# Contracting 128 rows, not 32, in the bias matmuls of a mixture-of-experts layer

### What does this kernel compute?

```python
# slots: b=16, e=16 experts, s=64 slots, d=256;  Wg, Wu: (16, 256, 512);  Wd: (16, 512, 256)
slots = einsum('bnd,bnes->besd', x, dispatch)
gate  = gelu(einsum('besd,edf->besf', slots, Wg) + bg[None, :, None, :])
up    = einsum('besd,edf->besf', slots, Wu) + bu[None, :, None, :]
eout  = einsum('besf,efo->beso', gate * up, Wd) + bd[None, :, None, :]
out   = einsum('bns,bso->bno', combine, eout.reshape(b, e * s, d))
```

### Which lines change?

`bias_rows` and `pick` get 128 partitions. GpSimd clears all of `bias_rows` near the start, and the rows 32 to 127 stay zero; the low and high bias rows are written to the first 32 as before. Both matmuls that use them contract 128 rows.

```diff
-    bias_rows = sb("bias_rows", [2 * E, 2, F], F32R)
-    pick, pick_f32 = sb("pick", [2 * E, E], F32R), sb("pick_f32", [2 * E, E])
+    bias_rows = sb("bias_rows", [P, 2, F], F32R)
+    pick, pick_f32 = sb("pick", [P, E], F32R), sb("pick_f32", [P, E])
...
+    s_zero = sem("bias_rows_cleared")
...
-                pe.matmul(bank(free), pick[:, 0:1].to_broadcast([2 * E, R]), bias_rows[:, 0, :], start=True, stop=True)
+                pe.matmul(bank(free), pick[:, 0:1].to_broadcast([P, R]), bias_rows[:, 0, :], start=True, stop=True)
...
-            pe.matmul(dst, pick[:, e:e + 1].to_broadcast([2 * E, R]), bias_rows[:, w, :], start=True, stop=False)
+            pe.matmul(dst, pick[:, e:e + 1].to_broadcast([P, R]), bias_rows[:, w, :], start=True, stop=False)
...
         pool.memset(pick_f32[:], 0.0)
+        pool.memset(raw(bias_rows[:]), 0.0).then_inc(s_zero, 1)
...
-            pool.tensor_tensor(bias_rows[:], raw(bias_rounded), bias_in, ALU.add).then_inc(s_bias, 1)
+            pool.wait_ge(s_zero, 1)
+            pool.tensor_tensor(bias_rows[0:2 * E], raw(bias_rounded), bias_in, ALU.add).then_inc(s_bias, 1)
```

### Where does the old version spend its time?

The page is one execution under the profiler, slowest core; times in us unless marked ns, Lnnn a source line. Parts: engine busy times, 40 slices in busy tenths (PEclk is TensorE's granted clock), DMA queues, the critical chain, the costliest instruction groups (busy, mean ns, idle before and its releaser), DMA issues.

```text
span 227.6 us, 3688 instructions; the slowest of 8 cores (223.6 to 227.6 us)
## 1 busy us (share of the span) xinstructions
PE 188.7 (83%) x1000; PEld 148.2 (65%) x1000; DVE 155.1 (68%) x250; ACT 135.0 (59%) x260; POOL 103.8 (46%) x76
## 2 busy tenths in 40 slices
PE   3065699986998768889998959599999999999961
PEld 2055697765887756556766737477777877777751
DVE  0047659999876847889647559994777777776332
ACT  0072245872758534669789469666767777776321
POOL 2028902563652466500945519923665545456200
PEclk9999589997699967999799999999999999999997
DMA  4986540000000530000084899899787587700001
GB/s 120 253 218 183 166 154 1 1 1 0 3 0 3 172 106 0 1 3 0 0 243 149 220 330 329 257 302 313 262 270 256 169 268 248 274 0 0 0 3 40
DMA packets 21543, 30.27 MB, mean 133 GB/s; under 512 B 1722, under 2 KB 12250, under 8 KB 21524
## 3 DMA queue, kind: packets, MB, share of 16 engines
q1 hardware_dynamic: 21252, 29.51, 41.2%
q10 hardware_dynamic: 272, 0.52, 0.9%
HBM read 29.80 MB, written 0.23 MB: 132 GB/s over the span
## 4 chain that ended last, share of the span: by engine, by line
PE 55%; DVE 13%; issue 11%; ACT 9%; DMA 8%; POOL 1%; ACTq 0%; DVEq 0%; SPq 0%; POOLq 0%
PE banks L381 16%; PE banks L383 13%; PE banks L382 12%; PE banks L635 4%; DMA shared<-in_ctx 4%; DMA weights_raw<-in_L_ffn_Wg 4%; PE banks L647 3%; DVE weights_lo L958 3%; ACT weights_hi L715 2%; DVE keys_values_lo L958 2%; ACT keys_values_hi L715 1%; PE banks L561 1%; PE banks L439 1%; ACT weights_raw L794 1%; PE banks L480 1%
## 5 line engine op out<-in xcount | busy, mean ns | idle before, releaser
L1361 POOL TENSOR_TENSOR weights_lo<-weights_raw,weights_hi 128x1024 fp32r<-128x1024 f32 x22 | 67.2, 3058 | 41.9 <-ACT weights_hi L715 41.9
L715 ACT ACTIVATE weights_hi<-weights_raw 128x1024 fp32r<-128x1024 f32 (+1 forms) x53 | 53.3, 1036 | 5.3 <-DMA weights_raw<-in_L_ffn_Wg 4.1
L958 DVE TENSOR_TENSOR keys_values_lo<-banks,keys_values_hi 64x256 fp32r<-64x256 f32 (+4 forms) x60 | 30.6, 520 | 23.4 <-ACT keys_values_hi L715 22.7
L715 ACT ACTIVATE keys_values_hi<-banks 64x256 fp32r<-64x256 f32 (+4 forms) x60 | 26.8, 459 | 30.8 <-PE banks L383 27.5
L958 DVE TENSOR_TENSOR weights_lo<-weights_raw,weights_hi 128x1024 fp32r<-128x1024 f32 (+1 forms) x27 | 39.2, 1455 | 2.4 <-ACT weights_hi L715 2.4
L381 PE MATMUL banks<-weights_hi,slots_hi 128*128 128x512 f32 x64 | 28.6, 446 | 0.0
L381 PE MATMUL banks<-weights_hi,keys_values_hi 128*128 128x256 f32 (+1 forms) x76 | 21.8, 286 | 5.8 <-DVE keys_values_lo L958 5.5
L715 ACT ACTIVATE weights_hi<-banks 125x448 fp32r<-125x448 f32 (+4 forms) x29 | 13.9, 494 | 19.4 <-PE banks L420 5.3
L383 PE MATMUL banks<-weights_hi,slots_lo 128*128 128x512 f32 x64 | 25.4, 397 | 0.0
L382 PE MATMUL banks<-weights_lo,slots_hi 128*128 128x512 f32 x64 | 25.3, 396 | 0.0
L383 PE MATMUL banks<-weights_hi,keys_values_lo 128*128 128x256 f32 (+1 forms) x76 | 21.4, 281 | 0.0
(11 more groups left out here) (156 smaller groups left out, 396.6 us busy)
## 6 DMA issues: line engine op xcount, KB each, us to landing
weights_raw<-in_L_ffn_Wg SPq DMA_DIRECT2D x16, 512.0 KB, 7.1
weights_raw<-in_L_ffn_Wu SPq DMA_DIRECT2D x16, 512.0 KB, 7.9
weights_raw<-in_L_ffn_Wd SPq DMA_DIRECT2D x16, 512.0 KB, 6.8
weights_raw<-in_L_ffn_slot_embeds SPq DMA_DIRECT2D x1, 1024.0 KB, 15.1
weights_raw<-in_L_xattn_Wk ACTq DMA_DIRECT2D x1, 512.0 KB, 9.6
weights_raw<-in_L_xattn_Wq SPq DMA_DIRECT2D x1, 512.0 KB, 11.5
weights_raw<-in_L_xattn_Wv SPq DMA_DIRECT2D x1, 512.0 KB, 12.7
weights_raw<-in_L_xattn_Wo SPq DMA_DIRECT2D x1, 512.0 KB, 6.2
```

Source lines behind the costliest of these rows:

```text
L715: return act.activation(dst, src, ACT.Copy, **kw)
L958: return dve.tensor_tensor(dst, src, raw(hi), ALU.subtract)
L1361: pool.tensor_tensor(w_lo[:, at, :], wraw[:, at, :], raw(w_hi[:, at, :]), ALU.subtract).then_inc(s_ws_lo_pool[piece], 1)
```

### What were the times without the change?

| | before |
|---|---|
| median of 2 runs | 230.96 us (230.73 to 231.19) |
| profiled execution, time / span of slowest core | 229.21 / 227.6 us |
| PE, weight loads, VectorE, ScalarE, GpSimd busy | 83, 65, 68, 59, 46% |
| bias matmuls of the experts (L635) | x32, mean 493 ns |
| clock-keeping matmuls (L561) | x14, median 392 ns |
| chain that ended last | PE 55%, DVE 13%, issue 11%, ACT 9%, DMA 8% |
| time from issue to landing of a 512 KB load | median 7.7 us |

### Did it help?

Faster: a run takes 4.3% less time than it did.

The changed kernel takes 221.38 us (median of 11 runs, 219.97 to 231.23), the kernel before, run beside it, 231.05 us (median of 10). The ratio is 0.9566, 95% interval 0.953 to 0.9602: 4.3% faster. The profiled execution took 219.98 us, and its slowest core had a span of 218.3 us (227.6 before).

A forecast was written before the change was run, and what follows sets the result against it. The prediction took TensorE, never resting in the expert stage from 147 us, as the bound: 231.0 - 7.7 (22 expert biases) - 1.5 (earlier matmuls) + 0.7 (given back) = 222.5 us, range 219.5 to 226.5.

The forecast's parts named there:

- The row count as the cause: Around each bias matmul: changing contracted rows 128 to 32 and back costs 0.39 us extra; 128 rows everywhere should remove it.
- rival: At the bias matmuls: extra steps come from the broadcast column as weights and stay; 230.8 us; within 2% given 0.12.
- The price of one bias: Expert stage from 147 us: 0.35 us saved per bias matmul, mean of gate and up; 22 of them give 7.7 us.
- Given back later: Expert stage: 0.7 us lost again to VectorE and loads arriving less early; an expert takes some 5.5 us, not 6.24.
- the second limit: Loads, 130 to 160 us: already full DMA engines hold the experts to their pace, leaving about 226 us; no separate chance.
- The earlier stages: Before 147 us: ten bias and fourteen clock-keeping matmuls, among waits for VectorE and a load, save 1.5 us together.
- The added clearing: On GpSimd: the extra clearing falls where GpSimd waits for inputs and costs nothing.

### Why was the prediction right, and where its sum was off?

**The main cause.** Going from matmuls of 128 contracted rows to one of 32 and back cost TensorE 0.39 us per bias matmul, and 128 rows in the bias matmul take that away. In an up projection the three starts around the bias took 1.08 us before and 0.69 us after, which is three ordinary steps of 0.23 us. From the middle of expert 5's turn to the last bias matmul TensorE is the limit and never idle; 20 bias matmuls lie there, the last one at its end, and that stretch fell from 60.75 to 53.11 us on the mean of the cores: 7.64 us, or 0.38 us for each. That is most of the 9.7 us by which the median fell (231.05 to 221.38 us).

**The row count as the cause: right, and shown.** The prediction blamed the change in contracted rows, and named as rival that one column, broadcast to 128, serves as weights. The changed kernel still loads a broadcast column and has no extra, so the rival fell with the first trace. Nor was it the zeroed memory or the larger tensors: with its operands held in 64 partitions, with the same clearing, the bias matmul kept the full extra (1.09 us for three steps) and the kernel took 229.11 us, ratio 0.9974 (0.993 to 1.0018); in 96 partitions it had none (0.70 us) and took 220.82 us, ratio 0.9594. So what costs is neither 32 rows as such nor the number of missing rows, but a border between a matmul of at most 64 rows and one of over 64, as far as these four sizes tell. The Trainium skill, "TensorEngine Tiling (Array Packing)", sections "Tiling Modes" and "Key Properties", lists arrays of 32, 64 and 128 rows and says that switching the tiling mode drains TensorE. The runs fit this, since 96 rows fit only the full array: they put 0.39 us on the two borders around one matmul. That such a switch is what happens at the borders is inferred; no trace shows it as such.

**How the cost arises.** Ordinarily a matmul's weights are loaded while the one before it still streams: after the change the bias's load began at 155.31 us and its matmul at 155.54. With 32 or 64 rows the load began only with its own matmul, and so did the load for the 128-row matmul behind it. With 32 rows the three starts then lay 0.32, 0.43 and 0.33 us apart where 0.23 is normal: a little is lost on entering, most on leaving, and some on the matmul after. The load itself was no dearer: 180 ns for 32 rows before and 188 for 128 after, in the medians. The Trainium skill, "TensorE: Matmul & The Clock Gate", section "LDWEIGHTS (loading the stationary operand)", says that a load's time follows the columns and not the rows; the trace agrees.

**The price of one bias: too low.** The prediction took 0.35 us as the mean of both kinds, because the gate's bias follows transposes. Measured, the gate's saves 0.38 us (1.29 to 0.91) and the up's 0.39. For the 22 biases that it counted from the gate of expert 5 on, that is 8.5 us of TensorE's own time and not 7.7.

**Given back later: about right in size, and in one place.** It took 0.7 us back for VectorE and for loads arriving less early, and had every expert at some 5.5 us. From the gate's bias of expert 5 to the end, the mean of the cores fell from 80.19 to 72.33 us, 7.9 us of the 8.5: 0.6 us were given back. They were lost in expert 5's turn, where two biases gained nothing: from its gate's bias to the first product of the output biases, which contracts 16 rows, it took 5.43 us before and 5.45 after. On seven of the eight cores TensorE now waits there for VectorE's low part of the hidden values, idle for 0.56 us on the slowest core and not at all before; on two it runs at half its clock at the beginning of that turn. Behind it nothing was given back: two experts came down from 12.48 to 10.87 us, 5.44 us each, and in the window from 160 to 170 us VectorE went from 8.04 to 8.79 us busy and ScalarE from 7.43 to 8.50 while TensorE stayed at 10.00 of 10 us. Nor did the loads hold the experts to their pace, the second limit that the prediction named: from 150 to 160 us the DMA share was 1.04, 0.93 before, and TensorE was busy for all 10 us.

**The earlier stages: too low.** It counted 1.5 us for the ten earlier biases and the fourteen clock-keeping matmuls, since waits for VectorE and for a load stand between them. On the mean of the cores the gate's bias matmul of expert 5 starts 2.15 us earlier. That is still less than the 3.9 us of TensorE's own time that the ten biases ahead of it can save (10 x 0.385): the rest became waiting. TensorE's idle time between the first bias matmul and this one rose from 4.81 to 7.37 us on the mean, so the reason given was right and the gain was put too small. Of these 2.15 us some may belong to the clock and not to the biases, as the last section tells. With the low price of a bias, this made the sum of 222.5 us too high: it has 8.5 us of gain, where the medians show 9.7 and the means of the profiled cores 10.0.

On the slowest core TensorE idles 1.71 us ahead of the bias matmul of expert 3's up projection, for a low part of the weights, where it idled 0.57 us on the same core before. That matmul starts 1.19 us earlier (131.18 us, 132.37 before) and can't start sooner, because VectorE's work that it waits for also came only 1.20 us earlier (from 128.37 us on, 129.57 before). The chain on that core goes through the load of a gate piece, which ended at 131.16 us (122.61 and 8.55) and before the change at 132.35 us (123.64 and 8.71), again 1.19 us earlier. So the supply of weights as a whole moved by about 1.2 us there, and TensorE waited for the remainder.

With the clock-keeping matmuls alone at 128 rows 0.7% of the time went (228.70 us, ratio 0.993, 0.9884 to 0.9976), with those of the experts alone at 128 rows all of the gain was there (220.03 us, ratio 0.9577, 0.947 to 0.9684). What the clock-keeping ones give beside the others is not settled: the intervals leave room for nothing and for 1%.

**The added clearing: right.** Clearing the 128 bias rows took 0.95 us of GpSimd from 1.76 us on, and GpSimd's next work that waits for inputs starts at 14.32 us, with 10.36 us of idle time before it.

### What carries over to other kernels?

Where a small matmul, of a bias or a mask row, stands in a stream of full ones, look at the distances between starts on both sides of it and whether its weight load begins ahead of it. If they show a border cost and TensorE is the limit, pad the contraction with zeros until the border cost is gone: the added rows are free, as the 512 columns cost the same 0.23 us with 128 rows. Here 96 rows were enough, and 64 rows bought nothing that could be measured. Then look at the stages with waits in front: there less of what TensorE saves arrives (2.15 us of 3.9 here).

### What was not expected?

96 rows were as good as 128 (ratios 0.9594 and 0.9566, with overlapping intervals), so the operands needn't be as large as in this change. The kernel with 64 rows takes 61.3 us on seven of its cores for the stretch of 20 biases, where the kernel before takes 60.75, though its steps around the bias are the same to 0.01 us. On its slowest core the difference lies in two places, where the first matmul of a down product starts 0.47 us after its neighbour and not 0.23 (at 178.43 and 203.69 us), right after VectorE ended the low part that it needs. Why VectorE comes to that part later there isn't explained.

TensorE's granted clock fell to half (1.2 GHz, not 2.4) at different places in the two kernels. In the profile before it was half at 109 us on all eight cores, for about three microseconds from a start between 106.2 and 108.5 us; in the profiles of the other five kernels no core shows this. Windows of the slowest core, before and then after:

```profile
109.00:110.00 1.00, 1.00 (x6) 0.79 (x5) 0.92 (x2) 0.40 (x1) 1.00 (x1) 0.50 0.00 0
```

```profile
109.00:110.00 1.00, 1.00 (x10) 0.96 (x9) 0.97 (x2) 0.99 (x2) 1.00 (x1) 1.00 0.00 0
```

Later, after 130 us, it fell on two cores before and on five after. From the first bias matmul to the gate's of expert 5 the clock was half for 4.3 us before and 1.9 us after, on the mean of the cores. This may be a part of the 2.15 us gained ahead of expert 5's gate, and of the 0.7% of the kernel with the clock-keeping matmuls alone at 128 rows. The kernel with 64 rows, though, lacks the early fall too, and its first 16-row product in expert 5's turn starts no earlier than before (151.21 us on the mean of the cores, 151.00 before). With one profile of each kernel the question stays open.

The later fall can be seen on the changed kernel's slowest core, where TensorE idled 1.94 us around 134 us, waiting for VectorE. Windows of that core:

```profile
134.00:135.00 1.00, 0.04 (x1) 0.07 (x1) 1.00 (x3) 1.00 (x3) 0.00 (x0) 1.00 0.89 287
...
136.00:137.00 1.00, 1.00 (x6) 1.00 (x6) 1.00 (x2) 0.00 (x1) 1.00 (x1) 0.50 1.12 341
137.00:138.00 1.00, 1.00 (x7) 1.00 (x6) 0.57 (x1) 0.75 (x1) 1.00 (x1) 0.50 0.87 241
...
139.00:140.00 1.00, 1.00 (x6) 0.83 (x5) 1.00 (x1) 0.96 (x4) 1.00 (x2) 1.00 1.06 402
```

The lead of this core over the same core before shrank from 1.19 us (start of expert 3's up bias, 132.37 to 131.18) to 0.25 us (the next gate's bias, 138.18 to 137.93), and was 1.35 us again at the gate's bias after that (146.82 to 145.47). So a faster stream of matmuls left more idle time here, and a part of the gain went for a while into a slower clock, but this core had its lead back before the stage in which TensorE never rests.
